# Attention in front of a mixture of experts: stacks through DRAM, one batch of keys at a time, and a schedule written out

**Trace summary.** One profiled execution on the slowest core, in us unless ns is written; L12 is line 12 of the kernel. 1 busy time (PEld: TensorE's weight loads), 2 busy tenths in 40 slices (PEclk: granted clock), 3 DMA queues, 4 the chain that ended last, 5 costly groups with the idle time before them and its releaser, 6 DMA issues.

```text
span 1076.1 us, 15461 instructions
## 1 busy us (share of the span) xinstructions
PE 847.1 (79%) x4180; PEld 639.4 (59%) x4181; DVE 543.3 (50%) x1333; ACT 321.8 (30%) x608; POOL 283.4 (26%) x357
## 2 busy tenths in 40 slices
PE   5469889889889848839659938988947999999930
PEld 4136556556555536728548817866836888888820
DVE  3376657758758464504214302422375555555537
ACT  2015435445444533203113202312361222222200
POOL 3010101101101100560730370055061444444420
PEclk9868989999989978959769957998888999999975
DMA  7782853553552419621100210021161323333359
GB/s 134 187 225 59 235 142 103 133 139 106 132 141 89 139 40 331 118 79 59 54 25 19 83 49 24 0 98 39 51 90 50 98 97 97 97 97 97 97 165 333
DMA packets 123665, 117.09 MB, mean 109 GB/s; under 512 B 47855, under 2 KB 105319, under 8 KB 123623
## 3 DMA queue, kind: packets, MB, share of 16 engines
q1 hardware_dynamic: 114663, 97.67, 33.3%
q0 software_dynamic: 8960, 18.92, 5.2%
HBM read 57.06 MB, written 45.95 MB: 96 GB/s over the span
## 4 chain that ended last, share of the span: by engine, by line
PE 46%; issue 8%; DVE 4%; DMA 2%; SPq 1%; ACT 1%; DVEq 0%; POOL 0%; POOLq 0%; ACTq 0%
PE bank L1492 12%; PE bank L1493 12%; PE bank L1494 12%; PE bank L1565 6%; DVE w_lo L1411 2%; PE bank L1542 2%; PE bank L1558 2%; DMA w<-y_rows 1%; DVE x_sb L1400 1%; DVE x_sb L1475 1%; DMA y_rows<-ys,tile_home 0%; SPq L1148 0%; DMA xT<-xn2T_cols 0%; DVEq L1475 0%; ACT act_s L1260 0%
## 5 line engine op out<-in xcount | busy, mean ns | idle before, releaser
L1373 DVE TENSOR_TENSOR act_s<-act_s,bank 128x512 f32<-128x512 f32 x64 | 44.0, 687 | 203.5 <-ACT act_s L1260 156.7
L742 DVE TENSOR_REDUCE mx<-S 128x2 f32<-128x320 f32 x256 | 110.2, 481 | 26.2 <-PE S L905 26.1
L1221 POOL DMA_INDIRECT y_rows<-ys,tile_home x80 | 79.0, 987 | 133.7 <-DMA y_rows<-ys,tile_home 98.7
L1492 PE MATMUL bank<-xT_hi,s_hi 128*128 128x512 f32 x256 | 106.1, 414 | 9.9 <-issue 8.8
L1493 PE MATMUL bank<-xT_lo,s_hi 128*128 128x512 f32 x256 | 105.8, 413 | 9.8 <-issue 9.8
L1494 PE MATMUL bank<-xT_hi,s_lo 128*128 128x512 f32 x256 | 105.0, 410 | 7.5 <-issue 7.4
L558 ACT ACTIVATE probs<-S 128x512 f32<-128x512 f32 x160 | 91.9, 602 | 56.0 <-PE S L916 46.0
L1260 ACT ACTIVATE act_s<-bank 128x512 f32<-128x512 f32 x64 | 38.2, 598 | 231.8 <-remote 131.4
L1201 POOL DMA_INDIRECT slots_x<-w,idx x64 | 62.9, 982 | 162.2 <-DMA w<-xn_rows 140.8
L905 PE MATMUL S<-k_max,q_st 96*128 96x320 f32 x256 | 77.4, 368 | 24.8 <-DMA k_max<-stacks 18.8
L1492 PE MATMUL bank<-s_hi,act_hi 128*128 128x256 f32 x256 | 75.8, 296 | 25.7 <-issue 23.5
(11 more groups left out here) (161 smaller groups left out, 1628.3 us busy)
## 6 DMA issues: line engine op xcount, KB each, us to landing
slots_x<-zeros SPq DMA_DIRECT2D x8, 1280.0 KB, 5.5
xs<-slots_x SPq DMA_DIRECT2D x80, 128.0 KB
q_st<-qh SPq DMA_DIRECT2D x128, 64.0 KB, 2.5
w<-y_rows SPq DMA_DIRECT2D x16, 512.0 KB, 8.2
w<-in_L_ffn_routed_w_dram SPq DMA_DIRECT2D x4, 1792.0 KB, 16.6
x_sb<-in_x_dram SPq DMA_DIRECT2D x4, 1024.0 KB, 7.8
q_st<-ql SPq DMA_DIRECT2D x64, 64.0 KB, 2.0
xn_rows<-xn2c SPq DMA_DIRECT2D x8, 512.0 KB, 2.7
```

The costliest lines, as they stand in the source:

```text
L742: v.reduce_max(mx[:, t, :, p], S[banks[kind, u]][:, 0:2 * KP].rearrange("p (k i) -> p i k", i=2), AX).then_inc(sa_read, 1)
L1221: pool.indirect_dma_start(out=y_rows, out_offset=bass.IndirectOffsetOnAxis(ap=tile_home[i][:], axis=0), in_=ys[i][:], in_offset=None).then ...
L1492: mm(out_, lhs_hi, rhs_hi, start=start, stop=False)
```

**Old kernel.**

| what | us |
|---|---|
| median time of 3 runs (968.44 to 976.74) | 972.19 |
| span of the profiled execution | 1076.1 |
| TensorE busy, of the span | 847.1 |
| VectorE busy | 543.3 |
| ScalarE busy | 321.8 |
| GpSimd busy | 283.4 |

**Task.**

```python
q = jnp.einsum('bqe,hed->bhqd', layernorm(x), wq) + bq[None, :, None, :]
k = jnp.einsum('bke,hed->bhkd', ctx, wk) + bk[None, :, None, :]
v = jnp.einsum('bke,hed->bhkd', ctx, wv) + bv[None, :, None, :]
attn = jax.nn.softmax(jnp.einsum('bhqd,bhkd->bhqk', q, k) / sqrt(16), axis=-1)
att = jnp.einsum('bhqk,bhkd->bhqd', attn, v)          # heads side by side: 256 features
x = x + tanh(g_xattn[0]) * (att @ wo + bo)
x = x + tanh(g_ffn[0]) * moe(layernorm(x))            # shared expert + top 2 of 16
```

**Modification.** The steps' loop is replaced by eleven steps written out. The table of places becomes one of times, with offsets per engine, and from it a table of PSUM banks is made: five for scores and maxima, one for all transposes, one for projections, one for weighted sums. Keys and values of a batch are made two steps ahead of their use; stacked queries and keys each go through DRAM with one store per part and one load per part. There are three buffers of stacked queries and two of stacked keys, and one array of keys serves both maxima and scores. The last group of weighted sums, with its division, goes with the output projection into the next step. Shared weights are loaded in step 5 and split in step 7.

```diff
+EARLY = {
+    "S1": (-1, -1, -0.46, 0.7), "A1": (0.89,), "P1": (-0.33,), "L1": (1.14, 1.32, 2.32, 2.55), "N0": (4.35,),
+    "N1": (6.76,), "Q0": (7.5,), "Q1": (8.95,), "QW0": (7.9,), "QR0": (11.33,), "QW1": (8.62,), "QR1": (13.05,),
...
-        def run_steps(eng, step):
-            step(eng, -2, -1, 0, True, False, False, False)
...
-            with eng.Fori(0, B - 2) as b:
-                step(eng, b * 2 + 2, b + 1, 0, True, True, True, True)
-                step(eng, b * 2 + 3, b + 1, 1, True, True, True, True)
...
+                for q in range(-2, NCH + 1):
+                    step(q)
...
-        T0, T1, M, PV = ps("T0"), ps("T1"), ps("M"), ps("PV")
-        S = [ps(f"S{i}") for i in range(4)]
+        T0, M, PV = ps("T0"), ps("M"), ps("PV")
+        RING = 5
+        S = [ps(f"S{i}") for i in range(RING)]
+        banks = bank_table(NCH, RING)
...
+        q_st.append(over("shared_w", 0, "q_st2", [ROWS + 2, PAIRS, CH], F32R))
...
-        k_max = sb("k_max", [ROWS, PAIRS, 2 * KP], F32R)
-        k_st = sb("k_st", [ROWS + 2, PAIRS, 3 * HALF + 2 * P], F32R)
+        k_st = [sb(f"k_st{i}", [ROWS + 2, PAIRS * KW], F32R) for i in range(2)]
...
-                for part, src in enumerate((kh, kl, kh)):
-                    for j in range(HALF_PAIRS):
-                        sp.dma_start(
-                            stacks[j::HALF_PAIRS, QUAD * part:QUAD * (part + 1)].rearrange("c r b n -> r c (b n)"),
-                            raw(src[QUAD * j:QUAD * (j + 1)]).rearrange("r c b n -> r c (b n)")).then_inc(k_stacked, 16)
-                sp.wait_ge(k_stacked, 16 * 3 * HALF_PAIRS)
-                def place_queries(n, k, c, back):
...
-                    sp.wait_ge(ql_ready, 2 * n + 3 + c)
-                    for part, src in enumerate((qh, qh, ql)):
-                        for j in range(HALF_PAIRS):
-                            sp.dma_start(raw(q_st[k][QUAD * part:QUAD * (part + 1), c * HALF_PAIRS + j, :]),
-                                         raw(src[QUAD * j:QUAD * (j + 1), c, :])).then_inc(q_loaded[k][c], 16)
...
+                def load_keys(b):
+                    if b >= 2:
+                        sp.wait_ge(st_done, 20 * 2 * (b - 1))
+                    sp.wait_ge(k_stored, 32 * (b + 1))
+                    for part, src in enumerate((0, 1, 0)):
+                        sp.dma_start(
+                            raw(k_st[b % 2][QUAD * part:QUAD * (part + 1), :]).rearrange(
+                                "r (p n) -> r p n", n=KW)[:, :, 0:2 * KP],
+                            key_rows[src, :, :, b, :].rearrange("p r n -> r p n")).then_inc(kst_loaded[b % 2], 16)
+                def store_queries(e, c):
+                    half = slice(c * HALF_PAIRS, (c + 1) * HALF_PAIRS)
+                    sp.wait_ge(qh_ready, 2 * e + c + 1)
+                    sp.dma_start(query_rows[e, 0, half].rearrange("j r n -> (j r) n"), raw(qh[:, c, :])
+                                 ).then_inc(q_stored[c], 16)
...
+                def load_queries(e, c):
+                    half = slice(c * HALF_PAIRS, (c + 1) * HALF_PAIRS)
+                    if e >= 3:
+                        sp.wait_ge(st_done, 20 * (e - 2))
+                    sp.wait_ge(q_stored[c], 32 * (e + 1))
+                    for part, src in enumerate((0, 0, 1)):
+                        sp.dma_start(raw(q_st[e % 3][QUAD * part:QUAD * (part + 1), half, :]),
+                                     query_rows[e, src, half].rearrange("j r n -> r j n")
+                                     ).then_inc(q_loaded[e % 3][c], 16)
...
+                def turn_sums(q, g):
+                    pe.wait_ge(oT_ready, 4 * q + g + 1)
+                    for t in range(CHUNK_TILES):
+                        last = turn(PV[:, t * P:(t + 1) * P], oT[:, t * P:(t + 1) * P], ident[:])
+                    last.then_inc(o_done, 1)
...
+                        if q == NCH - 1 and kind == "ST" and u % 4 == 3 and u < 16:
+                            high_weights(2 * (u // 4))
+                    if q == NCH - 1:
+                        high_down_weights()
```

More of the change, by code:

```diff
@@ L18 @@
 EPS = 1e-5
-PLACES = {
[7 rows of a table removed]
-}
[L32 to L62, removed]
@@ L65, in bank_holders @@
[L65 to L79, removed]
+EARLY = {
+    "S1": (-1, -1, -0.46, 0.7), "A1": (0.89,), "P1": (-0.33,), "L1": (1.14, 1.32, 2.32, 2.55), "N0": (4.35,),
+    "N1": (6.76,), "Q0": (7.5,), "Q1": (8.95,), "QW0": (7.9,), "QR0": (11.33,), "QW1": (8.62,), "QR1": (13.05,),
+}
@@ new lines, with step_events @@
+PREV = {
[4 rows of a table added]
+}
+KEYS = {
+    "CT": (-0.95,), "KB": (7.7,), "KS": (8.48,), "KD": (13.72,), "VB": (9.92,),
+}
+LATER = {
+    "PE": {},
+    "ACT": {"C0": 0.22, "MT": 0.25, "XX": 0.48},
+    "DVE": {"VB": 0.2, "S1": 0.15, "W1": 0.12},
+    "POOL": {"P1": 0.52, "P2": 0.32, "KS": 1.33},
+    "SP": {"QW1": 0.97, "RO": 0.74, "ZS": 2.11, "QR1": 0.89, "TO": 0.51, "MD": 0.01, "QR0": 0.57},
+}
+def step_events(q, chunks, engine):
+    tables = []
+    if 0 <= q + 2 < chunks:
+        tables.append(EARLY)
+    if 0 <= q + 1 < chunks:
+        tables.append(FRONT)
+    if 0 <= q < chunks:
+        tables.append(BACK)
+    if 0 <= q - 1 < chunks:
+        tables.append(PREV)
+    placed = [(place, kind, u) for table in tables for kind, places in table.items() for u, place in enumerate(places)]
+    if q == -2:
+        placed += [(-2, "CT", 0), (-1.9, "KB", 0), (4, "KS", 0)]
+    if q == -1:
+        placed += [(-2 + 0.1 * b, "CT", b) for b in range(1, chunks // 2)] + [(-1.6, "VB", 0)]
+    if q >= 0 and q % 2 == 0 and q + 2 < chunks:
+        placed += [(KEYS[kind][0], kind, q // 2 + 1) for kind in ("KB", "KS", "KD", "VB")]
+    if 0 < q < chunks and q % 2 == 0:
+        placed.append((1.5, "VD", q // 2))
+    return [(kind, u) for place, kind, u in sorted(placed, key=lambda e: e[0] + LATER[engine].get(e[1], 0))]
@@ new lines, in bank_of, with bank_table @@
+def bank_of(q, kind):
+    if kind in ("ST", "SA"):
+        return "S"
+    if kind in ("PV", "PV3", "VB"):
+        return "PV"
+    if q < 0 and kind in ("CT", "KB"):
+        return "S"
+    if q == -2 and kind == "Q1":
+        return "S"
+    if kind in ("W0", "W1", "Q0", "Q1", "RT"):
+        return "M"
+    if kind in ("CT", "KB", "N0", "N1", "X0", "XX", "C0", "C1", "MT"):
+        return "T"
+    return None
+def bank_table(chunks, ring):
+    table, last, turn = {}, {}, 0
+    for q in range(-2, chunks + 1):
+        for kind, u in step_events(q, chunks, "PE"):
+            bank = bank_of(q, kind)
+            if bank is None:
+                continue
+            at = 0
+            if bank == "S":
+                at, turn = turn % ring, turn + 1
+            table[q, kind, u] = at, last.get((bank, at))
+            last[bank, at] = q, kind, u
+    return table
@@ L91, in flamingo_block @@
     REM = SK - P
+    RP = KP - P
     T = B * SQ
@@ L96, in flamingo_block @@
     HALF = P // 2
+    KW = 2 * KP + HALF
+    HV = HD + 1
     SCALE = float(HD) ** -0.5
@@ L182, in flamingo_block @@
         assert place["q_st1"] == place["q_st0"] + 4 * KC * 2 * SH
+        q_st.append(over("shared_w", 0, "q_st2", [ROWS + 2, PAIRS, CH], F32R))
+        at = PAIRS * CH
+        kf = over("shared_w", at, "kf", [P, 2, KP])
+        kh, kl = (over("shared_w", at + (2 * n + 1) * 2 * KP, f"k{n}", [P, 2, 2 * KP], F32R) for n in range(2))
+        assert at + 5 * 2 * KP <= KC * 2 * SH + HT * D
         wq_sb, wk_sb, wv_sb = (sb(n, [P, KC, H, HD]) for n in ("wq_sb", "wk_sb", "wv_sb"))
@@ new lines, in load_remaining_values @@
+                def load_remaining_values(b):
+                    after(sp, pv_done, 8 * b)
+                    sp.wait_ge(v_kept, 2 * (b + 1))
+                    for j in range(4):
+                        at = HALF * (j // 2) + j % 2
+                        first = 8 * (j // 2) + j % 2
+                        sp.dma_start(v_rem[at:at + 2 * REM - 1:2, :, QUAD * j:QUAD * j + HV],
+                                     v_rest[:, first:first + 7:2, :]).then_inc(v_loaded, 16)
+                load_x(0, 1, x_loaded[0])
@@ new lines, in _ @@
+                for w_sb, w, done in ((wk_sb, wk, wk_loaded), (wv_sb, wv, wv_loaded)):
+                    for kc in range(KC):
+                        act.dma_start(w_sb[:, kc], w[:, kc * P:(kc + 1) * P, :].rearrange("h p d -> p h d")
+                                      ).then_inc(done, 16)
+                    if w is wk:
+                        act.dma_start(bk_sb[:], bk.rearrange("(c h) d -> (h d) c", c=2), allow_slow_non_contiguous=True
+                                      ).then_inc(wk_loaded, 16)
@@ new lines, in keep_keys @@
+                def keep_keys(b):
+                    keys_bank = bank(2 * b - 2, "KB", b)
+                    if b == 0:
+                        act.wait_ge(wk_loaded, 16 * (KC + 1))
+                    act.wait_ge(kT_done, 2 * b + 2)
+                    after(act, kl_ready, b)
```

(162 more changed lines are left out.)

558 lines of the change are left out of this document (279 added, 279 removed), and 11 rows, old and new, of tables (PLACES, PREV).

**Effect.** The edit cost 0.66% of the run time.

The changed kernel takes 980.3 us (977.72 to 981.46, seven runs), the kernel before 973.5 us (seven runs). The ratio is 1.0066, with an interval of 1.0043 to 1.0089: the change costs 0.7%, where 934 us and a gain of 4% had been forecast.

What follows compares the result with a forecast made beforehand. TensorE was taken to bound the attention steps, something else the start ahead of them. Start 22, waits 14 and tail 2 us sum to 38 us, all on the path, giving 934 us, range 905 to 964.

Steps and rivals of the forecast that it cites:

- an earlier start of the steps: Ahead of attention's steps: keys and values of one batch made first, maxima at 30 to 36 us, steps start 22 us earlier.
- waits that end: In the attention steps: the wait for negated maxima mostly goes, other small waits lose a few us; together 14 us.
- 2 us in the tail: Tail behind the steps: shared weights' splitting moves ahead, but a serial chain of the last chunk remains; 2 us gained.
- wait for the negated row maxima: In the steps: 10.8 us in four waits should mostly go, through a third query buffer and an earlier transpose.
- only fill idle time: In later steps: the other three batches' keys and values fit TensorE's 28.6 us of idle time there.
- The strongest way to the other side: Shared transpose bank and sums turned in their bank idle TensorE 6 us in eight steps: 48 us, 998 us; slower 0.12.

**Why the prediction was wrong.**

The forecast was 934 us, a gain of 38 us: 22 us from an earlier start of the steps, 14 us from waits that end, 2 us in the tail. The change cost 0.7% (980.3 against 973.5 us). The main cause is that TensorE's wait for the negated row maxima, which was to go, grew from 11.2 to 24.6 us; with these transfers issued by ScalarE instead of SyncE, attention ended at 394.8 us instead of 415.2, against 403.8 in the kernel before. The second is the last chunk's step, which became 10.6 us longer.

**The wait for the negated maxima should have gone; it doubled.** This was the step that failed. The argument was that a third query buffer and an earlier transpose give these two small transfers (16 KB each) time. They were ready in time, but SyncE issues the steps' transfers in one fixed order, and the change put six query loads of 256 KB and, in every other step, the keys' store, wait and load ahead of them. Where SyncE had no such loads left to issue, in four of the eight chunks, the argument held and TensorE did not wait. In the four others the issue came 2.8, 4.1, 4.1 and 1.4 us after the maxima were ready, and the score matmul 6.0 to 7.0 us after the end of the issue: 24.6 us of waiting.

With these transfers alone moved to ScalarE they were issued at once in every chunk, and the wait fell to 7.1 us. Some 12 of the 17.5 us are the earlier issue; the rest is a shorter way from issue to score matmul in the first and the fourth chunk. The kernel went from 1.0066 of the kernel before to 0.9955 (0.9924 to 0.9985), about 11 us by ratios from two chips; in the traces attention ends 20.4 us earlier. With the keys put behind the maxima on SyncE instead, the maxima were in time, the keys were not, and the kernel took 1.0119 of before.

The Trainium skill, page "DMA: Bandwidth & Descriptors", section "Issuing engines are not separate DMA queues", says that issuing from several engines only saves the issuing sequencer's time, "which is usually small relative to the DMA itself". The larger part of the gain agrees with the first half, since it is time before the issue; the second half does not fit, for that time was 1.4 to 4.1 us ahead of a landing of 6 to 7 us. The Trainium skill, same page, section "Queues, rings and completion order", gives SyncE and ScalarE a ring each on every DMA engine, served in turn. No run here shows that this shortens a landing: from ScalarE it was 2.9 us in the first chunk, where the query loads were issued after it, and 6.1 and 6.7 us in the two others that TensorE waited for.

**The earlier start was right in kind and too large.** The first maxima were forecast for 30 to 36 us and came at 40.0 (56.0 before): queries and keys each pass through DRAM, and TensorE waits 7.8 us for the queries at that place. From there to the first score matmul it took 30.1 us instead of the 24.9 that the forecast had kept, since the first of the late maxima stood in front of it (a wait of 10.8 us instead of 5.3). So the first score matmul came 11.0 us earlier instead of 22; with the transfers on ScalarE it came 18.5 us earlier.

**The steps gain nothing even without that wait.** Forecast were 14 us; some 5 of them could come only in the start, where the first of the old waits stood. With the transfers on ScalarE TensorE waits 2.0 us for the maxima in the seven steps from the first score matmul to the last chunk's, instead of 5.9, and the steps take 269.8 us against 270.6. The forecast took it that the keys and values of three batches, moved from the start into the steps, would only fill idle time. Their projections take TensorE 9.6 us there. Even so its busy time rose only from 244.3 to 246.0 us (other matmuls took less, and the turning of one chunk's last sums moved behind these steps), and its idle time fell only from 26.3 to 23.8 us. Old waits went: those of the transposes for copies and divisions fell from 11.3 to 3.0 us. New ones came: those for VectorE's reading of the maxima rose from 2.3 to 10.3 us, those for the exponentials from 1.0 to 6.4. VectorE is busy for 201.1 us in these steps instead of 184.1, which fits the first of them, but how much is the moved work and how much the new order was not measured apart.

**The tail was counted as 2 us better; the last step is 10 us worse.** The tail kept its length (30.9 against 31.1 us). The step in front of it had no term in the forecast: the last chunk's scores take 31.6 us from the first matmul to the last instead of 21.0. That step has no row maxima to fill it, before or after, and it now holds the turning of the previous chunk's last sums, part of the split of the shared weights, and that chunk's output projection later than before. The two halves of the projection start 0.9 and 3.0 us after the first of these score matmuls (at 351.7 us) in a second trace of the kernel before:

```profile
352.63 1.99 PE L830 MATMUL M<-wo_sb,ctxnT 128*128 128x256 f32 x8 [0.24 <-ACT ctxnT L529]
...
354.70 1.89 PE L830 MATMUL PV<-wo_sb,ctxnT 128*128 128x256 f32 x8
```

and 4.2 and 7.5 us after it (at 352.7 us) in the changed kernel:

```profile
356.92 1.97 PE L951 MATMUL M<-wo_sb,ctxnT 128*128 128x256 f32 x8 [0.52 <-ACT ctxnT L593]
...
360.18 1.99 PE L951 MATMUL M<-wo_sb,ctxnT 128*128 128x256 f32 x8 [0.61 <-DVE x_sb L789]
```

Putting the split back behind the last step took 2.8 us off the 31.6 in the trace and 0.2% off the time, which its interval does not separate from nothing. Placing the second norm's transposes later removed TensorE's wait of 3.8 us and 4.1 of the 31.6 us, and left the time as it was (ratio 1.0065). Some 6.5 to 8 us of the 10.6 stay with either; that they come from the later projection is argued from these rows, and was not tried.

**The strongest way to the other side did not happen.** Feared was that the single bank for transposes, and the weighted sums turned in the bank that they were summed in, would leave TensorE idle for 6 us in each step. In the changed kernel's seven steps the waits for a copy of the sums are 0.6 us in all, and those of the transposes for the divided sums 1.1 us. A loss was foreseen as possible, but for this reason and not for the one that the runs show.

With the three edits together (maxima on ScalarE, split behind the last step, norm later) the kernel takes 0.9839 (0.9794 to 0.9884) of the kernel before, 957.0 us: some 16 us of the 38 forecast were there to be had.

**What to carry to other kernels.**

A small transfer that a stage waits for should not stand behind bulk loads on the same issuing engine: the profile shows it as the time between the producer's end, the issue, and the consumer's start. Another issuing engine took away the time before the issue here; the time after it was not reliably shorter. When a change adds buffers and moves loads, list each issuing engine's order anew, with the waits in it, since each holds back what follows. Work that is moved into "idle time" of an engine that is 90% busy needs a price of its own, on the engines that feed it too, and the last, shorter step of a pipeline is to be looked at by itself.

**What the runs showed of the hardware.**

From the end of the issue of two transfers of 16 KB to the matmul that waited for them it took 3.2 to 6.8 us when SyncE issued them in the kernel before, 6.0 to 7.0 us when SyncE issued them in the changed kernel, and 2.9 to 6.7 us when ScalarE did: which engine issued them did not by itself set the time. In the 4.2 us behind a wait of 3.84 us TensorE's granted clock was 0.50, against 0.98 in the wait itself, and a weighted sum took 1.94 us instead of 1.07. The same expert block took 573.3 to 575.3 us in four traces on one chip and 563.8 and 564.1 us in two on another, with TensorE's busy time 497 and 494 us, so 9 us of a kernel of 970 can belong to the chip. And the kernel before gave one trace of 1076 us, with much of TensorE's idle time in the expert block put down to nothing named, and one of 977 us: a trace far above the timed runs should be taken again before stages are subtracted.
